# A mixture-of-experts kernel: experts ranked by tile count, weights loaded by rank, preparation spread over 21 tiles

### What is the reference?

```python
var = jnp.mean(x * x, axis=-1, keepdims=True)
xn = rms_w * (x * jax.lax.rsqrt(var + EPS))
gate = xn @ wg_W + wg_b + (genre_embed @ gg_W + gg_b)
topk_w, topk_i = jax.lax.top_k(jax.nn.softmax(gate, axis=-1), 2)
cw = jnp.sum(jax.nn.one_hot(topk_i, E) * topk_w[..., None], axis=-2)
h1 = jax.nn.relu(jnp.einsum('bsh,ehm->bsem', x, W1) + b1)      # 256 -> 512
h2 = jax.nn.relu(jnp.einsum('bsem,emn->bsen', h1, W2) + b2)    # 512 -> 512
out_e = jnp.einsum('bsen,enh->bseh', h2, W3) + b3              # 512 -> 256
return x + jnp.einsum('bseh,bse->bsh', out_e, cw)
```

### What was edited?

Experts are ranked by their number of tiles, the largest first, and tiles follow that order. The rank order is written to SBUF (`order`); the weight loads and the b3 loads read an expert's index from there and use it as an address, so they are issued once the order is known, and the copy of x to the output is issued ahead of them. A rank's first tile is then at least 4 times the rank. Two ranks are made ready before tile 0; for the other six, one chunk's step at a time is spread over three tiles per rank, in 21 tiles that are written out. `parameters` works on one rank, and reads the bias terms at an address from `order`. Chunks are staged in six places in turn. TensorE runs 56 matmuls on ones ahead of tile 0's transposes. The core of the diff:

```diff
-PEELED = 3 * RING
-
-EARLY = 5
-SQUARED = 12
-
-GUEST = {3: ("lo", 2), 4: ("lo", 3), 5: ("lo", 4), 6: ("lo", 5), 7: ("hi", 5), 8: ("lo", 6), 9: ("hi", 6),
-         10: ("lo", 7), 11: ("hi", 7)}
-
-RINGED = {0: (0, 1, None), 1: (1, 1, None), 2: (2, 1, None), 12: (0, 2, 0), 13: (1, 2, 1), 14: (2, 2, 2),
-          15: (0, 3, 12)}
-
-BEHIND = {5: 7, 6: 9, 7: 11}
-LOWS_AT = {0: (4, 5), 1: (6, 7), 2: (8, 9), 3: (10, 11, 12), 4: (13,), 5: (14, 15)}
-SQUARES_AT = {0: (12, 13), 1: (14,), 4: (15,)}
-HIGHS_AT = {2: 5, 3: 6, 5: 7}
-SUMS_AT = {2: 6, 5: 7}
-PARAMETERS_AT = {1: 5, 4: 6, 5: 7}
-assert max(LOWS_AT) < PEELED and sorted(GUEST | RINGED) == list(range(CHUNKS))
-assert all(2 * e + 1 in sum((LOWS_AT[i] for i in LOWS_AT if i <= e - 2), ()) for e in range(2, E))
-SUMS_AFTER_BATCH = {1: 2, 4: 3, 7: 4}
+PEELED = 7 * RING
+T_FIRST = 2 * N // T // E
+
+FRONT = 2
+PACE = 3
...
+PLACES = 6
+PLACE = [0 if q == CHUNKS - 1 else q % PLACES for q in range(CHUNKS)]
+BEFORE = [max([p for p in range(q) if PLACE[p] == PLACE[q]], default=None) for q in range(CHUNKS)]
+LOWS_AT, SQUARES_AT, SUMS_AT, HIGHS_AT, PARAMETERS_AT = {0: 2, 1: 3}, {}, {}, {}, {}
+for rank in range(FRONT, E):
+    begin = PACE * (rank - FRONT)
+    SQUARES_AT.update({begin: 2 * rank, begin + 1: 2 * rank + 1})
+    SUMS_AT[begin + 2] = rank
+    HIGHS_AT.update({begin + 2: 2 * rank, begin + 3: 2 * rank + 1})
+    LOWS_AT.update({begin + 3: 2 * rank, begin + 4: 2 * rank + 1})
+    PARAMETERS_AT[begin + 3] = rank
+    assert begin + 4 <= T_FIRST * rank - 2
+assert max(LOWS_AT) < PEELED
...
+SUMS_BEHIND_BATCH = 4
...
+WARM_TILES = 56
...
@@ sync: loads @@
+            for n in range(OUT_PARTS):
+                rows = slice(n * N // OUT_PARTS, (n + 1) * N // OUT_PARTS)
+                sp.dma_start(out[rows, :], x[rows, :]).then_inc(s_out0, 16)
+            sp.wait_ge(s_order, 1)
+            for e in range(E):
+                label = sp.value_load(order[0:1, e:e + 1], min_val=0, max_val=E - 1)
+                for q in (2 * e, 2 * e + 1):
+                    if q == PLACES:
+                        sp.wait_ge(s_xg[1], SUB * 16)
+                    if BEFORE[q] is not None:
+                        wait_lows(sp, BEFORE[q])
+                    sp.dma_start(staged(q), weights[bass.ds(label * 2 + q % 2, 1), :, :].rearrange("c p f -> (c p) f"))\
+                      .then_inc(s_w[PLACE[q]], 16)
+                sp.dma_start(prm[:, e, 12:PRM], b3[bass.ds(label, 1), :].to_broadcast([P, H])).then_inc(s_b3[e], 16)
...
@@ gpsimd @@
-            def parameters(first, n):
-
-
-
-                es = slice(first, first + n)
-                one, two = bound[:, es, 0], bound[:, es, 1]
-                w1_sq, w2_sq = fsq[:, es, 0], fsq[:, es, 2]
-                pool.wait_ge(s_wsc, first + n)
+            def parameters(e):
+
+                label = pool.value_load(order[0:1, e:e + 1], min_val=0, max_val=E - 1)
+                one, two = bound[:, e, 0:1], bound[:, e, 1:2]
+                w1_sq, w2_sq = fsq[:, e, 0:1], fsq[:, e, 2:3]
+                pool.wait_ge(s_wsc, e + 1)
+                pool.wait_ge(s_b3[e], 16)
...
-            link(parameters(0, EARLY))
+            pool.wait_ge(s_order, 1)
+            for e in range(FRONT):
+                link(parameters(e))
...
@@ scalar @@
-            for q in range(4):
-                squares(q)
             act.wait_ge(s_diff, 1)
             act.activation(ex, cand_ex, ACT.Exp).then_inc(s_exp, 1)
-            for e in range(EARLY):
+            for q in range(2 * FRONT):
+                squares(q)
+            for e in range(FRONT):
                 weight_scales(e)
-                if e == EARLY - 1:
-                    act.wait_ge(s_wsq, 2 * SQUARED)
                 high_parts(2 * e)
                 high_parts(2 * e + 1)
-                if 2 * e + 4 < SQUARED:
-                    squares(2 * e + 4)
-                    squares(2 * e + 5)
-            weight_scales(EARLY)
...
-                for q in squared:
-                    squares(q)
-                if late is not None:
-                    if late > EARLY:
-                        weight_scales(late)
-                    wait_lows(act, BEHIND[late])
-                    high_parts(2 * late)
-                    high_parts(2 * late + 1)
+                if high is not None:
+                    if high % 2 == 0:
+                        weight_scales(high // 2)
+                    if high // 2 == E - 1:
+                        wait_lows(act, 10)
+                    high_parts(high)
+                if squared is not None:
+                    squares(squared)
...
@@ vector @@
-            link(dve.tensor_tensor_scan(tend, ones8, ntile, 0.0, ALU.mult, ALU.add))
-            link(dve.tensor_tensor(ntile, tend, ntile, ALU.subtract))
-            link(dve.tensor_scalar(ntile, ntile, float(T), None, ALU.mult))
+            link(dve.scalar_tensor_tensor(key, ntile, float(E), rank[:, :], ALU.mult, ALU.add))
+            link(dve.tensor_tensor(above, key.unsqueeze(1).to_broadcast([P, E, E]),
+                                   key.unsqueeze(2).to_broadcast([P, E, E]), ALU.is_gt))
+            dve.tensor_tensor(weighed, above, ntile.unsqueeze(1).to_broadcast([P, E, E]), ALU.mult)
+            link(dve.tensor_reduce(rank_of, above, AX.X, ALU.add))
+            dve.tensor_tensor(at_rank, rank_of.unsqueeze(1).to_broadcast([P, E, E]),
+                              i_tile[:, 0:E].unsqueeze(2).to_broadcast([P, E, E]), ALU.is_equal)
+            link(dve.tensor_reduce(first_slot, weighed, AX.X, ALU.add))
+            link(dve.tensor_tensor(at_rank, at_rank, i_tile[:, 0:E].unsqueeze(1).to_broadcast([P, E, E]), ALU.mult))
+            dve.tensor_tensor(tile_end, first_slot, ntile, ALU.add)
+            link(dve.tensor_reduce(order_f, at_rank, AX.X, ALU.add))
+            dve.tensor_copy(order[:, :], order_f).then_inc(s_order, 1)
+            link(dve.tensor_scalar(first_slot, first_slot, float(T), None, ALU.mult))
...
-                for q in late[:1]:
-                    low_parts(q)
+                if late is not None:
+                    low_parts(late)
                 finish(i, s)
-                for q in late[1:]:
-                    low_parts(q)
 
...
@@ tensor @@
-                if b in SUMS_AFTER_BATCH:
-                    weight_sums(SUMS_AFTER_BATCH[b])
+                if b == SUMS_BEHIND_BATCH:
+                    for e in range(FRONT):
+                        weight_sums(e)
...
-                    wait_lows(pe, 2 * min(i, E - 1) + 1)
+                    wait_lows(pe, 2 * min(i // T_FIRST, E - 1) + 1)
...
-            weight_sums(5)
             pe.wait_ge(s_from, 1)
+            keep_busy(WARM_TILES, ones16[:, :], bank[6])
             transpose_x(0, 0, 1)
             layer1(0, weights_at(0))
```

More of the change, by code:

```diff
@@ L104, in build_moe @@
         etile = sb("etile", [P, TILES], I32)
+        order = sb("order", [P, E], I32)
         cfrom = sb("cfrom", [P, RING, SUB], I32)
@@ L148, in build_moe @@
         sx, inv_sx = small[:, 4, 0:1], small[:, 4, 1:2]
-        ntile, tend = small[:, 5, 0:E], small[:, 5, E:2 * E]
-        ones8, genre = small[:, 6, 0:E], small[:, 6, E:2 * E]
+        ntile, first_slot = small[:, 5, 0:E], small[:, 5, E:2 * E]
+        tile_end, genre = small[:, 6, 0:E], small[:, 6, E:2 * E]
         at = [0]
@@ L175, in build_moe @@
         cmp_t = take(TILES * E)
+        above, at_rank, weighed = (take(E * E).rearrange("p (a b) -> p a b", a=E) for _ in range(3))
+        key, rank_of, order_f = (take(E) for _ in range(3))
         et_f = take(TILES)
@@ L205, in staged @@
         def staged(q):
[L207 to L210, removed]
+            place = PLACE[q]
+            if place < STAGES:
+                return stage[:, place, :]
+            part, e = ((w_lo, 7), (w_hi, 7), (w_lo, 6))[place - STAGES]
+            return part[:, e * WE:(e + 1) * WE].bitcast(F32)
         def ej(ap):
@@ L240, in build_moe @@
         s_x = [sem(f"s_x{c}") for c in range(Q4)]
-        s_w = [sem(f"s_w{c}") for c in range(STAGES)]
+        s_w = [sem(f"s_w{c}") for c in range(PLACES)]
         s_out0 = sem("s_out0")
-        s_b3 = sem("s_b3")
+        s_b3 = [sem(f"s_b3{e}") for e in range(E)]
         s_wgs = sem("s_wgs")
@@ L253, in build_moe @@
         s_pow = sem("s_pow")
-        s_guest = [sem(f"s_guest{q}") for q in GUEST]
+        s_order = sem("s_order")
         s_wsq = sem("s_wsq")
@@ L300, in wait_staged @@
         def wait_staged(engine, q):
[L302 to L305, removed]
+            engine.wait_ge(s_w[PLACE[q]], 16 * PLACE[:q + 1].count(PLACE[q]))
         block = ctx.enter_context(nc.Block())
@@ L381, in _ @@
                       allow_small_or_imprecise_dtypes=True).then_inc(s_const, 1)
-            def parameters(first, n):
-                es = slice(first, first + n)
-                one, two = bound[:, es, 0], bound[:, es, 1]
-                w1_sq, w2_sq = fsq[:, es, 0], fsq[:, es, 2]
-                pool.wait_ge(s_wsc, first + n)
```

(54 more changed lines are left out.)

### What does the profiler show before the change?

How to read it: one execution, slowest core, us unless ns; L and a number is a source line. 1 busy time by engine, 2 the same in 40 slices (tenths; PEclk the granted TensorE clock), 3 DMA queues, 4 the chain that set the end, 5 groups by cost and what they waited for, 6 DMA issues and landing times.

```text
span 542.8 us, 13907 instructions
## 1 busy us (share of the span) xinstructions
PE 474.0 (87%) x4284; PEld 419.1 (77%) x4285; DVE 328.0 (60%) x601; ACT 303.0 (56%) x616; POOL 293.4 (54%) x395
## 2 busy tenths in 40 slices
PE   7715617997999799999999999999999999999982
PEld 5505515886887698889888988898889888988871
DVE  5889937796887465556545654565456645664540
ACT  7879932766857454455445544554545454545430
POOL 3300075087878775666566555655565556655432
PEclk8955556998999999999999999999999999999996
DMA  8999154021232242231223222323232323333000
GB/s 318 423 421 395 76 184 126 3 40 21 59 103 40 42 68 48 40 51 40 52 39 49 44 50 44 48 38 58 39 48 40 58 39 48 49 52 42 1 1 0
DMA packets 19977, 45.30 MB, mean 83 GB/s; under 512 B 4972, under 2 KB 14254, under 8 KB 17774
## 3 DMA queue, kind: packets, MB, share of 16 engines
q0 software_dynamic: 14976, 18.64, 20.8%
q1 hardware_dynamic: 4896, 26.26, 12.5%
q10 hardware_dynamic: 77, 0.04, 0.1%
HBM read 36.52 MB, written 14.42 MB: 94 GB/s over the span
## 4 chain that ended last, share of the span: by engine, by line
PE 70%; POOL 12%; ACT 8%; issue 5%; DVE 3%; POOLq 1%; DMA 1%; ACTq 0%
PE bank L968 49%; PE bank L991 16%; POOL out L446 4%; ACT w_hi L531 3%; ACT w_hi L550 3%; PE bank L952 3%; POOL area L433 2%; PE bank L879 2%; POOL bound L391 1%; PE bank L890 1%; ACT unread_late L531 1%; ACT area L585 1%; POOL cto L428 1%; DVE area L824 1%; DMA area<-in_x,tab_from 1%
## 5 line engine op out<-in xcount | busy, mean ns | idle before, releaser
L968 PE MATMUL bank<-area,w_hi 128*128 128x256 f16 x1872 | 314.5, 276 | 12.0 <-DVE area L824 8.5
L968 PE MATMUL bank<-area,w_lo 128*128 128x256 f16 x936 | 257.7, 275 | 0.0
L585 ACT ACTIVATE area<-bank,cprm 128x256 f32<-128x256 f32 x312 | 158.4, 559 | 128.9 <-PE bank L968 117.2
L968 PEld LDWEIGHTS bank<-area,w_hi 128*128 x1872 | 184.0, 99 | 37.1 <-issue 14.3
L822 DVE CAST area<-area 128x512 f16<-128x512 f32 x156 | 70.8, 454 | 167.1 <-ACT area L585 166.6
L446 POOL DMA_INDIRECT out<-area,cto x78 | 127.7, 1637 | 47.7 <-issue 33.8
L991 PE MATMUL bank<-w_hi,area 128*128 x624 | 110.2, 275 | 3.7 <-DVE area L824 3.7
L824 DVE TENSOR_TENSOR area<-area 128x512 f16<-128x512 f32 x156 | 108.2, 694 | 5.4
L433 POOL DMA_INDIRECT area<-in_x,cfrom x72 | 79.1, 1099 | 42.6 <-POOL cfrom L428 31.6
L968 PEld LDWEIGHTS bank<-area,w_lo 128*128 x936 | 92.5, 99 | 11.7
L991 PE MATMUL bank<-w_lo,area 128*128 x312 | 85.8, 275 | 0.0
(11 more groups left out here) (156 smaller groups left out, 338.7 us busy)
## 6 DMA issues: line engine op xcount, KB each, us to landing
stage<-in_weights SPq DMA_DIRECT2D x7, 1024.0 KB, 5.5
w_lo<-in_weights SPq DMA_DIRECT2D x6, 1024.0 KB, 23.5
area<-in_x SPq DMA_DIRECT2D x8, 512.0 KB, 7.1
out<-in_x SPq DMA_DIRECT2D x8, 512.0 KB, 11.6
w_hi<-in_weights SPq DMA_DIRECT2D x3, 1024.0 KB, 26.5
out<-area,cto POOLq DMA_INDIRECT x78
area<-in_x,cfrom POOLq DMA_INDIRECT x72, 2.9
prm<-in_b SPq DMA_DIRECT2D x1, 1024.0 KB, 25.6
```

Of the source, the lines that this page charges most:

```text
L585: act.activation(to[:, m * T:(m + 1) * T], ps_h[layer][b][:, a * T:(a + 1) * T], ACT.Relu, bias=cprm[:, slot, 4 + 4 * layer + m:5 + 4 * la ...
L968: ins = nc.tensor.matmul(banks[m // 2][:, (m % 2) * T:(m % 2 + 1) * T], wp[:, bass.ds(w + at_w, P)], xp[:, cols], start=(k == 0 and n == 0 ...
```

### How fast was the old version?

| what | value |
|---|---|
| median of three runs | 546.1 us (544.77 to 546.47) |
| profiled execution, own time | 544.55 us |
| its span in the trace | 542.8 us |
| PE busy | 474.0 us, 87% |
| DVE, ACT, POOL busy | 328.0, 303.0, 293.4 us |
| granted PE clock, mean | 0.924 of full speed |
| granted PE clock from 28 to 84 us | 0.50 |

### What was expected?

The prediction took TensorE's matmuls to bound the kernel from its second ten tiles on, about 10.9 us a tile. Credits of 1 + 3 + 5 = 9 us off 546.1 gave about 537 us, range 528 to 545.

### What happened to the run time?

Run time went down by 1.6%.

The change took the kernel from 545.4 to 537.15 us, medians of four runs each; the ratio is 0.984 with a 95% interval from 0.982 to 0.986. The profiled execution took 536.82 us, its span 534.8 us.

A forecast was written before the change was run, and what follows sets the result against it.

The forecast's parts named there:

- The chances: Whole kernel, forecast 537 us: faster 0.82, same 0.06, slower 0.12.
- The first tiles, 5 us credited: First tiles: TensorE lost 8.5 us to three waits for VectorE; spreading the preparation over 21 tiles should return 5 us.
- bunched preparation: First tiles before the change: VectorE followed ScalarE and GpSimd under it, and TensorE lost 8.5 us in three waits.
- It just fits: GpSimd between tiles: idle 2.39 us a tile, 7.2 in three tiles, holds one parameter chain of 7 us.
- The start of tile 0, 1 us earlier credited: Ahead of tile 0: less weight preparation, later sums, two parameter chains; start at 80 us against 80.58, 1 us credited.
- 80 us: Predicted start of tile 0: first parameters near 61 us, plus 7 for a second chain, plus 12 to the transposes.
- The warm-up, 3 us credited: Tile 0: lower clock cost 4.4 us; 56 warm-up matmuls ending some microseconds before it should return 3 us.
- The strongest way to slower: GpSimd's step stretches 2 us under VectorE's low parts: 36 us over six ranks, some 20 net, 566 us; slower 0.12.
- 36 us less 8.5 of waits and 4.4 of clock: Slower case: three tiles need 6 us more over six ranks, less waits and clock given back, some 20 us net.

### Why the total was right and three of its steps were wrong

The forecast was 537 us with 9 us gained, and the kernel took 537.15 us with 8.3 gained. That the total agreed was luck. Credited were 1 us at the start, 3 in tile 0 and 5 in the first tiles; the profiles show 1.4 us lost at the start, 1.7 gained in tile 0 by another cause than the one named, 6.1 gained in the tiles, and 1.7 at the end that nothing in the forecast covers.

The main cause of the measured gain is that GpSimd's late parameter chains hold up the early tiles less. Each chain made the copy of a tile's parameters late for ScalarE, and TensorE waited behind ScalarE and VectorE. Beyond their steady pace the 36 tiles after the first lost 12.8 us before the change and 6.7 us after, 6.1 us less. With the three late chains alone taken out of the kernel before, the loss was 4.7 us and the kernel took 536.0 us, as much as the whole change gains.

The chances do not fit the number. 537 of 546.1 us is 1.7% less; if faster means by over 2%, the forecast itself, like the measured 1.6%, is no change, to which it gave 0.06 against 0.82 for faster.

- **The first tiles, 5 us credited: right in place, 6.1 measured.** The prediction put it to bunched preparation on ScalarE and GpSimd together. Taking out the chains shows GpSimd's part as 8.1 of the 12.8 us lost before. With the change's work packed into two tiles a rank instead of three, the loss rose to 11.0 us, the time to 542.2 us and ScalarE's waits for the copy from 5.0 to 12.0 us. That points to the spacing of the chains, though the packing moved the other weight work closer too.
- **"It just fits", an idle 2.39 us a tile against a chain of 7 us in three tiles: wrong, short by 1 us in three tiles, and not the only measure.** GpSimd needed 33.8 us for three tiles where TensorE needs 32.75. In the chain of waits its first output write of every third tile shows it, with nothing but GpSimd in between:

```profile
163.48 1.64 POOL out L450
...
197.41 1.63 POOL out L450
...
230.97 1.64 POOL out L450
...
264.91 1.63 POOL out L450
```

  The term that the prediction left out of this sum is the step behind a chain: it took about 10.4 us, where later steps need 8.5. Room alone is not enough either. Four tiles a rank left GpSimd 2.95 us idle ahead of a chain, yet the copy came late by 1.49 us and the kernel took 541.5 us: the copy has a deadline inside one step. With the copy put ahead of the chain the loss fell from 6.7 to 3.3 us and the kernel took 535.0 us. As that also took some 0.4 us of idling out of each step with a chain, the earlier copy's own share is not shown. Of the 3.3 us, about 2 are the six weight sums that now stand on TensorE between tiles, 0.34 us each.
- **The start of tile 0, 1 us earlier credited: wrong, it came 1.45 us later** (82.03 against 80.58 us). The mechanism was right: sums behind the fifth one-hot batch, then two chains one behind the other. The chains began at 61.99 us where about 61 was assumed, and 1.15 us passed between them, in part while GpSimd read the second rank's index; those two terms make the 2 us that 80 us was short. With the second chain moved behind the first gathers tile 0 started at 76.5 us and the kernel took 532.1 us.
- **The warm-up, 3 us credited: wrong, worth nothing here.** Without it the first two groups of tile 0 took the same 5.31 and 8.03 us, and the kernel 537.8 us. The step that failed is that the clock would last: the 56 matmuls raised it (granted 0.72 from 69 to 75 us, 0.50 without them), TensorE then waited 7.4 us, and from 82 to 86 us it was 0.50 either way. The 1.7 us that tile 0 did gain come from the 72 matmuls of its second group (8.03 us, 9.71 before), at a higher granted clock (1.00 from 92 to 96 us, 0.60 before). They are not the warm-up's; what raised the clock sooner was not isolated. The kernel with four tiles a rank, the same up to there, took 9.70 us again, so this gain need not come back.
- **The end, unforeseen: 1.7 us shorter in the profiled execution.** The last 24 matmuls took 2.81 us against 4.47. The changed kernel without warm-up, and the kernel before without late chains, also had the short end (34.6 us from the last transposes), the four other variants the long one (36.3 us). Nothing in the diff touches it, so this 1.7 us is luck.

The strongest way to slower, a GpSimd step that stretches under VectorE's low parts, did occur: from first write to first write a step with a chain took 15.2 us and the next 10.4, where later steps need 8.5. But the third fell back to 8.2, so GpSimd was short by 1 us a rank, not by 6. Its price was also loose: 36 us less 8.5 of waits and 4.4 of clock is 23, not some 20.

### What carries over to other kernels?

An in-order engine with idle time on average can still be late for one consumer: check each long piece of work against the deadline of what stands behind it in the same step, and put the consumer's copy first if the data allow it. Where such work is spread, space it so that the engine does not fall behind; spacing it further did not help here, because what stood behind it was still late and the weight sums then cost tiles of their own. A warm-up for TensorE is lost if TensorE then waits: 7.4 us of waiting undid this one, and no run here shows one that paid. The trace of the wait behind it tells.

### What was not expected of the hardware?

An operation of GpSimd on 128x1 values took anything from 0.18 to 2.44 us, and the trace shows the longest beside VectorE's low parts. In the changed kernel, at tile 3 and then at tile 9 (timeline, both engines):

```profile
136.56 2.47 DVE L637 SCALAR_TENSOR_TENSOR w_lo<-w_hi,scale 128x1024 f16<-128x1024 f32 x2
136.97 2.15 POOL L392 TENSOR_SCALAR bound<-fsq,small 128x1 f32<-128x1 f32 x1
...
204.82 0.30 POOL L392 TENSOR_SCALAR bound<-fsq,small 128x1 f32<-128x1 f32 x1
205.15 2.47 DVE L637 SCALAR_TENSOR_TENSOR w_lo<-stage,scale,w_hi 128x1024 f16<-128x1024 f32 x2
205.31 1.16 POOL L393 TENSOR_TENSOR bound<-bound,small 128x1 f32<-128x1 f32 x1 [0.19 <-POOL bound L392]
```

The same instruction takes 0.30 us ahead of a pair of low parts and 2.15 us inside one; it ends 0.09 us after the pair does. A chain that meets a pair is the longer for it: in the kernel before, the chain of tile 4 met none and took 4.2 us from first to last operation, those of tiles 1 and 5 took 6.6 us. The Trainium skill, page "GPSIMD Engine Reference", section "8. Key points", says that GpSimd shares its SBUF interfaces with VectorE and contends with instructions that have two SBUF inputs; low parts read two, and the trace agrees.

The granted clock in short busy stretches differed between executions of nearly the same program: the last layer's 24 matmuls, behind the same 2.40 us of waiting, took 4.47 us in the kernel before, at a granted clock of 0.62, and 2.81 us in the changed one, at 1.00 (chain of waits, before, then after):

```profile
527.84 4.47 PE bank L991 x24
```

```profile
521.51 2.81 PE bank L988 x24
```

The Trainium skill, page "TensorE: Matmul & The Clock Gate", section "What's actually happening", says of a kernel's count of matmuls at the lower clock that it is "run-variable". The two ends, 34.6 and 36.3 us over eight kernels with the same code there, agree with that. A difference of this size at one place of a single profile is no evidence for a change.
